# Probabilities scaled on ScalarE, the B/C split kept in PSUM, and D times x summed by TensorE

**Trace summary.** One profiled execution on the slowest core, in us unless ns is written; L12 is line 12 of the kernel. 1 busy time (PEld: TensorE's weight loads), 2 busy tenths in 40 slices (PEclk: granted clock), 3 DMA queues, 4 the chain that ended last, 5 costly groups with the idle time before them and its releaser, 6 DMA issues.

```text
span 1549.3 us, 21811 instructions
## 1 busy us (share of the span) xinstructions
PE 1444.4 (93%) x6451; PEld 728.4 (47%) x6451; DVE 1111.5 (72%) x1220; ACT 1225.9 (79%) x1873; POOL 985.0 (64%) x566
## 2 busy tenths in 40 slices
PE   8788898889877888999999999999999999999997
PEld 5444545545544543444444444444444444444443
DVE  1497999998999967899998555555555555555553
ACT  2787787787774588888888888888888888888885
POOL 1077887787797665766676556655566556656664
PEclk9889999999999999999999999999999999999999
DMA  3022222222132100111110000000000000000000
GB/s 92 21 58 65 50 69 69 51 70 67 50 74 68 39 28 15 41 53 44 55 53 17 8 7 1 0 1 8 1 0 1 7 0 0 0 1 8 0 0 7
DMA packets 39571, 46.34 MB, mean 30 GB/s; under 512 B 5836, under 2 KB 37310, under 8 KB 39486
## 3 DMA queue, kind: packets, MB, share of 16 engines
q1 hardware_dynamic: 39486, 45.30, 11.0%
HBM read 43.57 MB, written 1.71 MB: 29 GB/s over the span
## 4 chain that ended last, share of the span: by engine, by line
PE 50%; POOL 24%; issue 17%; DVE 5%; ACT 3%; DMA 1%; POOLq 0%; SPq 0%; DVEq 0%; ACTq 0%
POOL m_lo L1293 12%; PE ysum L1117 7%; PE ysum L1118 7%; PE ysum L1119 7%; PE pair L1108 7%; PE pair L1110 7%; PE pair L1109 7%; POOL hc L776 7%; PE pair L1503 2%; DVE hs L764 1%; POOL rs L417 1%; POOL dt_q L601 1%; PE ysum L680 1%; POOL yb L637 1%; PE post L787 1%
## 5 line engine op out<-in xcount | busy, mean ns | idle before, releaser
L1293 POOL TENSOR_TENSOR m_lo<-m,m_hi 128x990 f16<-128x990 f32 x288 | 620.6, 2156 | 368.9 <-ACT m_hi L1206 368.0
L1200 ACT ACTIVATE m<-pair,b_T 128x495 f32<-128x495 f32 x768 | 488.6, 674 | 120.3 <-PE pair L1110 119.5
L1206 ACT CAST m_hi<-m 128x990 f16<-128x990 f32 x384 | 387.8, 1010 | 22.2 <-DVE m L1287 21.5
L1287 DVE TENSOR_TENSOR m<-m,pre 128x990 f32<-128x990 f32 x216 | 255.0, 1184 | 175.6 <-ACT m L1200 164.3
L1287 DVE TENSOR_TENSOR m<-m,post 128x990 f32<-128x990 f32 x168 | 198.7, 1185 | 148.7 <-ACT m L1200 148.5
L1117 PE MATMUL ysum<-m_hi,w_all 128*128 128x495 f16 x768 | 287.6, 375 | 9.8 <-POOL m_lo L1293 6.7
L1108 PE MATMUL pair<-x_hi,w_all 128*128 128x495 f16 (+1 forms) x768 | 286.9, 374 | 2.1 <-DVE yb L872 1.4
L1119 PE MATMUL ysum<-m_hi,w_all 128*128 128x495 f16 x768 | 286.9, 374 | 0.0
L1109 PE MATMUL pair<-x_lo,w_all 128*128 128x495 f16 (+1 forms) x768 | 286.7, 373 | 0.0
L1110 PE MATMUL pair<-x_hi,w_all 128*128 128x495 f16 (+1 forms) x768 | 286.6, 373 | 0.0
L1118 PE MATMUL ysum<-m_lo,w_all 128*128 128x495 f16 x768 | 286.5, 373 | 0.0
(11 more groups left out here) (266 smaller groups left out, 1365.8 us busy)
## 6 DMA issues: line engine op xcount, KB each, us to landing
cs<-c_rows SPq DMA_DIRECT2D x128, 185.5 KB, 3.0
stage<-in_L_ffn_w_dram SPq DMA_DIRECT2D x32, 512.0 KB, 3.9
out_dram<-o_rows SPq DMA_DIRECT2D x6, 192.0 KB
rows<-in_x_dram SPq DMA_DIRECT2D x1, 704.0 KB, 8.4
rows<-in_x_dram SPq DMA_DIRECT2D x1, 512.0 KB, 6.7
wrow<-in_L_tok_W_dram SPq DMA_DIRECT2D x1, 320.0 KB, 2.8
out_dram<-o_rows SPq DMA_DIRECT2D x5, 55.5 KB
rows<-in_x_dram SPq DMA_DIRECT2D x1, 256.0 KB, 3.5
```

The lines of the kernel that those rows point to most:

```text
L1200: act.activation(m[j % BUFS][:, h, :], up_bank[j % 2][h][:, 0:WIDE], ACT.Gelu, scale=1 / (XSCALE * WSCALE), bias=b1_T[:, bass.ds(BLOCKS * ...
L1206: act.copy(m_hi[j % BUFS][:], m[j % BUFS][:]).then_inc(hi_ready, 1)
L1287: dve.tensor_tensor(m[j % BUFS][:], m[j % BUFS][:], bank[:, 0:WIDE].unsqueeze(1).broadcast_to([P, HALVES, WIDE]), ALU.mult).then_inc(m_rea ...
L1293: eng.tensor_tensor(m_lo[j % BUFS][:], m[j % BUFS][:], m_hi[j % BUFS][:], ALU.subtract).then_inc(lo_ready[LO_ON[j]], 1)
```

**Old kernel.**

| what | value |
| --- | --- |
| time, median of 3 runs | 1549.68 us |
| time of the profiled execution | 1551.22 us, its span 1549.3 us |
| busy over the span: TensorE, VectorE, ScalarE, GpSimd | 93%, 72%, 79%, 64% |
| 410 to 460 us, scan stage: TensorE, VectorE, ScalarE, GpSimd busy | 40.83, 48.45, 40.68, 40.33 us |
| 640 to 700 us, expert stage: the same | 59.02, 56.23, 49.91, 42.81 us |
| scan of one state on VectorE (L764), x128 | 1696 ns each |
| product of GpSimd with C (L776), x128 | 1652 ns each |
| gate product on GpSimd (L637), three in 400 to 720 us | 1763 ns each |
| D times x plus the sum on VectorE (L872), two a sequence | 596 ns each |

**Task.**

```python
h = bn_relu(conv1d(x))                       # 8 sequences of 371 frames, 128 channels
# block 1, on layernorm(h): a selective scan, 256 inner channels, 16 states
xz = jnp.einsum('bld,ed->ble', x, in_proj_w)
x_in, z = jnp.split(xz, 2, axis=-1)
...
xc = jax.nn.silu(xc)                         # after a conv of 3 taps
dbc = jnp.einsum('bli,ei->ble', xc, x_proj_w)
delta = dbc[..., :1]
B_mat = dbc[..., 1:1 + d_state]
C_mat = dbc[..., 1 + d_state:]
delta = jax.nn.softplus(delta @ dt_w.T + dt_b)
A = -jnp.exp(A_log)
dA = jnp.exp(delta[..., None] * A[None, None])
x_c = (delta * xc)[..., None] * B_mat[:, :, None, :]
_, h = lax.associative_scan(_scan_combine, (dA, x_c), axis=1)
y = jnp.einsum('blis,bls->bli', h, C_mat)
y = y + xc * D_param
y = y * jax.nn.silu(z)
y = _layernorm(y, ln_g, ln_b)
return jnp.einsum('bli,di->bld', y, out_w)
# block 2, on layernorm(h): 64 experts, the 42 likeliest of each token weighted
probs = jax.nn.softmax(x @ router_w + router_b, axis=-1)
top_w, top_idx = jax.lax.top_k(probs, 42)
top_w = jax.nn.softmax(top_w, axis=-1)
...
h = jax.nn.gelu(jnp.einsum('td,edh->teh', xt, w1) + b1, approximate=False)
y = jnp.einsum('teh,ehd->ted', h, w2) + b2
out = jnp.einsum('ted,te->td', y, comb)
```

**Patch.** D times x is no longer added by VectorE: a diagonal matrix with D on it, made once, lets TensorE start the sum over the states with it, and VectorE multiplies that sum, out of PSUM, by the gate; GpSimd's gate product falls away. The rests of the split of B and C are written back to the PSUM bank `pre` instead of a tile in SBUF; so the matmul of the step sizes, which overwrites the bank, waits for the whole split, and the split's slots move forward and those of the step sizes back. In the routing VectorE makes the negative reciprocal of the softmax sum from the negated sum, and ScalarE scales the exponentials by it.

```diff
...
         pick = sb("pick", [P, 2 * STATES], BF16)
         two = sb("two", [P, 1])
+        diag = sb("diag", [P, HALVES, P])
         shift = [sb(f"shift{i}", [P, 1]) for i in range(2)]
         lift = [sb(f"lift{i}", [P, 1]) for i in range(2)]
         cen1, sq1, rs1 = (sb(n, [P, T]) for n in ("cen1", "sq1", "rs1"))
         xn1 = sb("xn1", [P, T + 2])
         dbc = sb("dbc", [64, T])
         raw = sb("raw", [P, 2 * HALVES, T])
-        rest = sb("rest", [P, T])
         dt_pos, dt_abs, dt_rec, dt_q0 = (
             sb(n, [P, HALVES, T]) for n in ("dt_pos", "dt_abs", "dt_rec", "dt_q0"))
...
 
         WHEN = {
-            "dbc": 0, "b_c_high": 0, "b_c_rest": 3, "dt0": 1, "dt_abs0": 4, "dt1": 3, "dt_abs1": 7, "b_c_mid": 6,
-            "b_c_low": 14, "dt_exp": 8, "dt_rec": 8, "dt_s": 9, "dt_squares": 15, "series1": 17, "series2": 21, "delta": 25,
+            "dbc": 0, "b_c_high": 0, "b_c_rest": 2, "dt0": 3, "dt_abs0": 6, "dt1": 5, "dt_abs1": 8, "b_c_mid": 3,
+            "b_c_low": 4, "dt_exp": 8, "dt_rec": 8, "dt_s": 9, "dt_squares": 15, "series1": 17, "series2": 21, "delta": 25,
             "dx": 27, "mean1": 7, "center1": 10, "sq1": 10, "var1": 12, "rsqrt1_scalar": 14, "rsqrt1_vector": 18, "newton1": 15,
             "root1": 15, "norm1": 16, "x_in0": 20, "raw0": 21, "x_in1": 21, "raw1": 23, "z_in0": 25, "raw2": 27,
-            "z_in1": 29, "raw3": 31, "silu": 31, "sum_up": 5, "gate": 4, "mean2": 6, "center2": 8, "sq2": 9,
+            "z_in1": 29, "raw3": 31, "silu": 31, "sum_up": 5, "mean2": 6, "center2": 8, "sq2": 9,
             "var2": 8, "rsqrt2_scalar": 10, "rsqrt2_vector": 12, "newton2": 12, "root2": 11, "norm2": 12, "out_proj": 14, "residual": 17,
             "mean3": 15, "center3": 19, "sq3": 17, "var3": 19, "rsqrt3_scalar": 20, "rsqrt3_vector": 23, "newton3": 23, "root3": 24,
...
 
         TAIL = {
-            "sum_up": 0, "gate": 0, "mean2": 3, "center2": 5, "sq2": 6, "var2": 4, "rsqrt2_scalar": 8, "rsqrt2_vector": 8,
+            "sum_up": 0, "mean2": 3, "center2": 5, "sq2": 6, "var2": 4, "rsqrt2_scalar": 8, "rsqrt2_vector": 8,
             "newton2": 9, "root2": 8, "norm2": 8, "out_proj": 8, "residual": 11, "mean3": 9, "center3": 11, "sq3": 12,
             "var3": 12, "rsqrt3_scalar": 15, "rsqrt3_vector": 15, "newton3": 15, "root3": 14, "norm3": 14, "logits": 14, "x_high": 16,
...
                     if h == 0:
                         pe.wait_ge(ev["drow_ready"], done(b))
-                        pe.wait_ge(ev["rest_ready"], done(b))
+                        pe.wait_ge(ev["bc_ready"], done(b))
                     else:
                         pe.wait_ge(ev["dtabs_ready"], done(2 * b))
...
                 act.wait_ge(ev["y_ready2"], done(b - 3))
                 act.activation(xc[b % 3][:], raw[:, 0:HALVES, :], ACT.Silu).then_inc(ev["xc_ready"], 1)
-                act.wait_ge(ev["gated"], done(b - 3))
                 act.activation(zg[b % 3][:], raw[:, HALVES:2 * HALVES, :], ACT.Silu).then_inc(ev["zg_ready"], 1)
                 act.preload_act_table_set("natural_log_exp_and_others")
...
 
                 act.wait_ge(ev["rest_ready"], done(b))
-                act.copy(bc[q][64:128, :], rest[64:128, :]).then_inc(ev["bc_mid_ready"], 1)
+                act.copy(bc[q][64:128, :], pre[64:128, 0:T]).then_inc(ev["bc_mid_ready"], 1)
             for h in range(HALVES):
                 if hit(at, f"dt_abs{h}"):
...
             if hit(at, "b_c_rest"):
                 dve.wait_ge(ev["bc_hi_ready"], done(b))
-                dve.tensor_tensor(rest[:], pre[:, 0:T], bc[q][:], ALU.subtract).then_inc(ev["rest_ready"], 1)
+                dve.tensor_tensor(pre[:, 0:T], pre[:, 0:T], bc[q][:], ALU.subtract).then_inc(ev["rest_ready"], 1)
             if hit(at, "b_c_low"):
 
                 dve.wait_ge(ev["bc_mid_ready"], done(b))
-                dve.tensor_tensor(bc[q][96:128, :], rest[96:128, :], bc[q][96:128, :], ALU.subtract
+                dve.tensor_tensor(bc[q][96:128, :], pre[96:128, 0:T], bc[q][96:128, :], ALU.subtract
                                   ).then_inc(ev["bc_ready"], 1)
 
...
             eng.wait_ge(ev["bx_ready"], done(NS * (b - 1) - 1))
             eng.tensor_tensor(dx[q][:], delta[q][:], xc[b % 3][:], ALU.mult).then_inc(ev["dx_ready"], 1)
-
-        def make_gate(eng, b):
-            eng.wait_ge(ev["y_ready2"], done(b))
-            eng.tensor_tensor(yz[:], yb[:], zg[b % 3][:], ALU.mult).then_inc(ev["gated"], 1)
 
         def make_norm2(eng, b):
...
                 if b == 0:
                     pe.wait_ge(ev["zg_ready"], done(1))
+                for h in range(HALVES):
+                    pe.matmul(ysum[h][:, 0:T], diag[:, h, :], xc[b % 3][:, h, :], start=True, stop=False)
             pe.wait_ge(ev["hc_ready"], done(n))
             for h in range(HALVES):
-                last = pe.matmul(ysum[h][:, 0:T], ident[:], hc[n % HC_DEEP][:, h, :], start=(s == 0), stop=(s == NS - 1))
+                last = pe.matmul(ysum[h][:, 0:T], ident[:], hc[n % HC_DEEP][:, h, :], start=False, stop=(s == NS - 1))
             last.then_inc(ev["summed"], 1)
             if s == NS - 1:
...
         def post_tensor(pe, b, at, when=WHEN):
             if hit(at, "mean2", when):
-                pe.wait_ge(ev["gated"], done(b))
+                pe.wait_ge(ev["y_ready2"], done(b))
                 if b == 0:
                     pe.wait_ge(ev["raw_ready"], done(4 * 2 + 3))
...
             if hit(at, "exp_again", when):
 
+                act.wait_ge(ev["srec_ready"], done(b))
+                for i in range(3):
+                    last = act.activation(qn[:, i, 0:EXPERTS], ex[:, i, :], ACT.Copy, scale=srec[:, i:i + 1])
+                last.then_inc(ev["qn_ready"], 1)
                 act.wait_ge(ev["qn_ready"], done(b))
                 for i in range(3):
...
             if hit(at, "sum_up", when):
                 dve.wait_ge(ev["ysum_ready"], done(b))
+                dve.wait_ge(ev["yn_ready"], done(b - 1))
+                dve.wait_ge(ev["zg_ready"], done(b))
                 for h in range(HALVES):
-                    last = dve.scalar_tensor_tensor(out=yb[:, h, :], in0=xc[b % 3][:, h, :], scalar=vec[:, 2, h:h + 1],
-                                                    in1=ysum[h][:, 0:T], op0=ALU.mult, op1=ALU.add)
+                    last = dve.tensor_tensor(yz[:, h, :], ysum[h][:, 0:T], zg[b % 3][:, h, :], ALU.mult)
                 last.then_inc(ev["y_ready2"], 1)
             if hit(at, "center2", when):
...
                 dve.wait_ge(ev["ex_ready"], done(b))
                 dve.wait_ge(ev["ew_ready"], done(b - 1))
-                dve.reciprocal(wrec[:], ssum[:]).then_inc(ev["srec_ready"], 1)
-                dve.wait_ge(ev["srec_ready"], done(b))
-                dve.scalar_tensor_tensor(out=srec[:], in0=wrec[:], scalar=-2.0, in1=wrec[:], op0=ALU.mult, op1=ALU.add
-                                         ).then_inc(ev["nsrec_ready"], 1)
+                dve.memset(qn[:, :, EXPERTS:QCOLS], 1.0)
+                dve.tensor_scalar(wrec[:], ssum[:], -1.0, None, ALU.mult).then_inc(ev["nsrec_ready"], 1)
                 dve.wait_ge(ev["nsrec_ready"], done(b))
-
-                dve.tensor_tensor(qn[:, :, 0:EXPERTS], ex[:], over_experts(srec[:]), ALU.mult)
-                dve.memset(qn[:, :, EXPERTS:QCOLS], 1.0).then_inc(ev["qn_ready"], 1)
+                dve.reciprocal(srec[:], wrec[:]).then_inc(ev["srec_ready"], 1)
             for r in range(ROUNDS):
 
...
 
         def post_gpsimd(pool, b, at, when=WHEN):
-            if hit(at, "gate", when):
-                make_gate(pool, b)
             if hit(at, "root2", when):
                 make_root(pool, 2, b, "yn_ready", done(b - 1))
...
             dve.wait_ge(stage_in[i], 16 * (LAYERS * grp + layer))
             dve.wait_ge(ev["summed"], done(LAST))
-            dve.wait_ge(ev["gated"], done(SEQS - 1))
+            dve.wait_ge(ev["y_ready2"], done(SEQS - 1))
             if grp >= POST_GROUP:
                 dve.wait_ge(ev["comb_ready"], done(SEQS - 1))
...
                 first_z_in(pe, 1, xn_b, h)
             pe.wait_ge(rw_ready, 1)
-            pe.wait_ge(out_copied, 2)
+            pe.wait_ge(out_copied, 3)
             pe.wait_ge(ones_ready, 3)
             pe.wait_ge(pick_ready, 1)
...
             first_silu_x(act, 0)
             dt_scalar(act, 0, "b_c_high")
+            dt_scalar(act, 0, "b_c_mid")
             first_silu_z(act, 0)
             act.preload_act_table_set("natural_log_exp_and_others")
             dt_scalar(act, 0, "dt_abs0")
-            dt_scalar(act, 0, "b_c_mid")
             dt_scalar(act, 0, "dt_abs1")
             dt_scalar(act, 0, "dt_exp")
...
                 last = dve.tensor_scalar(out_gT[:, h, :], out_T[:, h, :], vec[:, 3, h:h + 1], None, ALU.mult)
             last.then_inc(out_copied, 1)
+            dve.wait_ge(ident_ready, 2)
             dve.wait_ge(a_exp_ready, 1)
             dve.tensor_scalar(a_neg[:], a_exp[:], -1.0, None, ALU.mult).then_inc(a_neg_ready, 1)
```

(9 more changed lines are left out.)

**Estimate beforehand.** VectorE was taken to pace the scan stage. Routing 13 us, split 7, plain products 1 and the seventh routing at the boundary 1, minus 1 at the start and a 2 us discount, gave 19 us: 1531 us, range 1520 to 1542.

**After the run.** Change in run time: +0.84%.

The changed kernel takes 1563.41 us (median of 4 runs, 1561.67 to 1565.46) against 1549.95 us of the kernel before, a ratio of 1.0084 (95% interval 1.0072 to 1.0097): 13.5 us slower. Its profiled span is 1560.2 us against 1549.3.

What follows compares the result with a forecast made beforehand.

Steps and rivals of the forecast that it cites:

- VectorE paces the scan stage, so time taken off it comes off the end: Scan stage: VectorE is busy 48.45 of 50 us; the expert stage waits for the last scan, so savings shorten the kernel.
- about 1 us at the start: Start of the kernel: the first step-size matmul now waits for the split, a loss of about 1 us.
- the 9 us to spare of every other engine: Scan stage, a 50 us stretch: every engine but VectorE has about 9 us to spare.
- The wait for the state sum can be partly filled by the earlier split: Scan stage: VectorE's wait for the state sum, 3.7 us over five, can be partly filled by moving the split earlier.
- The last subtraction of the split falls to about 0.5 us: B/C split on VectorE: reading PSUM, the last subtraction falls from 1517 ns to about 0.5 us; seven give 7 us.
- The sign change on three columns costs 0.1 to 0.9 us: Routing on VectorE: the added sign change costs 0.1 to 0.9 us.
- The routing with its scaling on ScalarE gives 2.1 us a sequence, 13 us in all: Routing: dropping VectorE's 1853 ns product and 980 ns step saves, net, about 2.1 us in each of six sequences, 13 us.
- The first drop's wait for ScalarE: Routing: ScalarE's three added scalings show as perhaps 0.3 us in the wait of VectorE's first drop.
- The plain products are worth 1 us: VectorE: D times x's multiply-add becomes a plain product, perhaps 0.1 us a sequence, counted as 1 us in the sum.
- Two more matmuls a sequence go into TensorE's slack: Scan stage: the two matmuls added per sequence fit into TensorE's spare time.
- The way to the other side: TensorE's split wait and added matmuls, and ScalarE's longer queue, delay casts and decays 3 us a sequence: 1554 us; slower: 0.05.

**Why the prediction was wrong.**

The prediction was 1531 us (1520 to 1542), 19 us faster; the kernel took 1563.41, 13.5 us slower.

The main cause is the new set of slots for the split of B and C and for the step-size matmuls. With these numbers alone in the kernel before it took 1575.81 us against 1550.11; with the split in PSUM and its slots together 1564.87 against 1551.33; and the changed kernel with split and slots put back took 1545.25 against 1550.84. So they cost 18 to 19 us within the changed kernel (1563.41 less 1545.25, or 13.5 slower against 5.6 faster), more than its whole loss.

They cost by the order of the queues, in two ways. First, VectorE's first subtraction was moved from behind a scan to ahead of it, where it waits for ScalarE's copy and holds up a scan that is ready: the wait was 3.0 us in the first sequence of the changed kernel. Moving it back by one slot gave 7.4 us with split and slots alone (1564.87 to 1557.44 us) and 4.1 us in the changed kernel (1563.41 to 1559.32); when each kernel is compared with the kernel before that was timed beside it, this is 6.2 and 5.0 us. Second, the later step-size matmuls stand in TensorE's queue in front of the mean of the second layernorm. In one sequence of the changed kernel it took 7.8 us from VectorE's product of sum and gate to its centering instead of 4.6, with 3.4 us of it idle. VectorE's wait before the centering, 60 to 560 us, was 3.0 us before, 13.6 with the new slots alone, 14.2 in the changed kernel and 6.5 with split and slots put back. So the slots bring this wait; that it is the step-size matmuls among them is read from the traces, as no run moved those matmuls by themselves. How the rest of the 18 us divides between them and the longer wait before the router's minimum (8.3 us before, 11.7 in the changed kernel, 8.3 with split and slots put back) stays open.

Point by point, each step of the prediction in a few words first:

- VectorE paces the scan stage, so time taken off it comes off the end. The second half is the step that failed. VectorE's busy time did fall by 20.3 us, about as summed, but the change also moved what its queue waits for, and its idle time over the span rose by 31.2 us. In 160 to 520 us it grew mostly before the centering (11.0 us instead of 1.7), the router's minimum (11.7 instead of 8.3) and the first subtraction (3.5 instead of none). The new slots entered the sum only as about 1 us at the start; they cost 18 to 19 us, and the first sequence alone lost 5.2. The first half was read from VectorE's fullest stretch up to 460 us, 48.45 of 50 us; in those from 160 to 410 us it was busy 44.5 to 47.2 us and TensorE 43.9 to 46.6, so the 9 us to spare of every other engine did not hold for TensorE there.
- The wait for the state sum can be partly filled by the earlier split. The wait of 3.7 us did go, but the same move put a wait in front of a scan.
- The last subtraction of the split falls to about 0.5 us. Right, 1517 to 553 ns. Of VectorE and GpSimd the Trainium skill, in "SBUF — State Buffer", section "Who interferes with whom", says that "a DVE instruction with at most one SBUF input, outside the 2-port perf modes, does not contend with GpSimd"; this case agrees, as the same subtraction with the rest still in SBUF and in the new slot took 1460 ns.
- The sign change on three columns costs 0.1 to 0.9 us. Mis-sized: 978 ns in the mean of six in the scan stage (0.47 to 1.13 us), as long as the 980 ns step before it. The same section of the Trainium skill counts tensor_scalar among what can wait for GpSimd, and this case agrees: each of the six ended with the GpSimd product that ran beside it, within 0.05 us, and the one that had no GpSimd work beside it, at 531 us, took 157 ns.
- The routing with its scaling on ScalarE gives 2.1 us a sequence, 13 us in all. Right in direction, too large in size. Adding the scaling to split and slots took 1564.87 to 1554.96 us, 9.9 us. Scaling and diagonal together, without split and slots, were worth 5.6 us (1550.84 to 1545.25), where the diagonal alone cost 1.4, so the scaling was worth about 7 beside it. The first drop's wait for ScalarE was 0.2 us where 0.3 was allowed.
- The plain products are worth 1 us. Right: 596 to 526 ns each, 1.1 us over the 16 of them.
- Two more matmuls a sequence go into TensorE's slack. Wrong: TensorE had slack in the mean of a stretch, not at that place. Alone, with VectorE's gate product, they cost 1.4 us (1552.71 us); in the changed kernel, with the clock at 0.59 and the step-size matmul behind them, taking them out gave 8.5 us (1554.96 us), and moving them to the middle of the sequence 5.8 (1557.63 us, its runs 1553.43 to 1559.03).
- The way to the other side was named (TensorE waiting for the whole split and adding two matmuls), with 1554 us and a chance of 0.05. The direction was the right one; but the loss doesn't need the wait for the whole split, since the slots without that wait were slower still (1575.81 us).

**What to carry to other kernels.**

When engines run fixed queues, a change of slots has to be costed as an edit of its own: for each piece moved, ask what now stands behind it in the queue and could have run, and where the piece's operand comes from. A piece that waits for another engine belongs behind the pacing engine's long instruction, whose time covers the wait, and not ahead of it; here one place was worth 6 to 7 us with split and slots alone, and 4 to 5 in the changed kernel. Slack in an engine's mean says nothing of the chain between two hand-overs: count what stands there, instruction by instruction.

**What the runs showed of the hardware.**

- TensorE's lower clock turned small delays into large ones. In the run with the slots alone TensorE was busy 2.78 of the 4 us from 200 us on, at a granted clock of 1.00, and 2.53 of the next 4, in which the clock fell to 0.50. From 206 to 216 us it worked without a gap at 0.50, and then had 0.95 and 1.00 again: four passes of 371 columns took 2.84 us instead of 1.41. Intervals between two scans that otherwise took 3.8 us took 7.2 us in this sequence and in another one.
- A VectorE instruction on three columns took as long as GpSimd's product beside it still had to run. The sign change of the changed kernel, with GpSimd's products, twice in the scan stage and once behind it, lines of the timeline:

```profile
423.42 1.62 POOL L773 TENSOR_TENSOR hc<-hs,cs 128x742 f32<-128x742 f32 x1
...
424.60 0.47 DVE L902 TENSOR_SCALAR wrec<-ssum 128x3 f32<-128x3 f32 x1
...
478.92 1.63 POOL L773 TENSOR_TENSOR hc<-hs,cs 128x742 f32<-128x742 f32 x1
...
479.70 0.87 DVE L902 TENSOR_SCALAR wrec<-ssum 128x3 f32<-128x3 f32 x1 [0.17 <-issue]
...
531.33 0.16 DVE L902 TENSOR_SCALAR wrec<-ssum 128x3 f32<-128x3 f32 x1 [0.17 <-issue]
...
531.61 1.63 POOL L773 TENSOR_TENSOR hc<-hs,cs 128x742 f32<-128x742 f32 x1 [2.46 <-PE ysum L677]
```

The first two sign changes ended at 425.07 and 480.57 us, GpSimd's products at 425.04 and 480.55; the third had none beside it and took 0.16 us. The multiply-add in its place before took 980 ns in the mean, and 0.16 us at 520 and at 590 us. Making the instruction simpler did not shorten it, while reading the rest from PSUM shortened the last subtraction of the split by 0.96 us (1517 to 553 ns).
